# Two attention layers on one core: z of four items and the gate of two turned by TensorE, not by the DMA; smaller loads; both ends reordered

## The edit

The change does the following.

1. For the first four items (`EARLY = 4`), `z` is turned in float32 on PE into the bank `ps_g`; ACT writes `zt_hi` and DVE writes `zt_lo` from there. For the last two items (`LATE = 30`), the gate is written to the buffer of `z`, turned on PE into half of `ps_qv`, and split from there. The DMA transposes of these items are gone.
2. The first loads of `x` come one sequence at a time for four sequences; `w_emb` comes in four parts of 256 KB for each layer; the identity has a semaphore of its own. The q and v bias of layer 0 comes as one row of 2 KB and is added by a matmul with K=1 (`bias_ones`, `bias_row`) in place of a broadcast load and a DVE step.
3. `normalise_y` takes `(y - mean) * rstd` with `y_neg = -mean`, made before `rstd`, in place of `y * rstd + y_shift` with `y_shift = -mean * rstd`, made after it; `y_offset` on DVE is gone. The variance step of the first four items moves from POOL to DVE.
4. `first_steps` and `last_steps` of all engines have a new order, and `first_steps` covers three items more before the loop begins. The embedding product of layer 0 still stands before `project_qv(at(0), ...)` on PE.

The diff, cut to its core:

```diff
-    X_GROUPS = ((0, 1), (1, 1)) + tuple((i, 2) for i in range(2, B, 2))
+    X_VAR_ON_DVE = 4
+    EARLY = 4
+    LATE = LAST - 2
+    X_GROUPS = tuple((i, 1) for i in range(4)) + tuple((i, 2) for i in range(4, B, 2))
...
             def first_steps():          # SP queue
+                load_column_terms()
+                load_k_weights()
+                load_masks()
+                load_qv_weights()
                 store_mask_rows()
-                turn_z_high(at(0))
-                turn_z_low(at(0))
+                load_bias_rows()
...
             def last_steps():           # SP queue
                 store(at(25))
-                turn_g_low(at(30))
-                turn_g_high(at(30))
-                turn_g_high(at(31))
-                turn_g_low(at(31))
...
+            def turned_z_high(a):       # ACT
+                j, p = a.index, a.parity
+                act.wait_ge(z_turned, j + 1)
...
+                nc.scalar.activation(zt_hi[p][:, :], ps_g[:, :], ACT.Identity, bias=z_plus[:, 0:1]).then_inc(zt_hi_made, 1)
...
+            def turned_g_high(a):
+                j, p = a.index, a.parity
+                act.wait_ge(g_turned, j - LATE + 1)
+                act.wait_ge(o_done, j - 1)
+                nc.scalar.activation(gt_hi[p][:, :], turned_g_bank(a), ACT.Copy, scale=G_SCALE).then_inc(gt_hi_made, 1)
...
             def first_steps():          # ACT
+                load_group(0)
+                load_identity()
+                load_group(1)
+                load_group(2)
+                load_cond()
+                load_embedding(0, 0)
+                load_embedding(0, 1)
+                load_embedding(0, 2)
+                exp_table()
+                load_embedding(0, 3)
+                load_indicators()
                 x_normalise(at(0))
-                z_high(at(0))
-                later_loads(0)
+                load_group(3)
+                load_group(4)
+                load_rows(1)
+                turned_z_high(at(0))
                 cond_half_tanh()
                 k_weights_high(0)
...
             def normalise_y(a):         # POOL
-                pool.wait_ge(y_shift_ready, j + 1)
+                pool.wait_ge(y_rstd_ready, j + 1)
...
-                    last = pool.tensor_scalar(part(y_z[p], t), part(y_n[p], t), y_rstd[p][:, t:t + 1],
-                                              y_shift[p][:, t:t + 1], ALU.mult, ALU.add)
+                    last = pool.tensor_scalar(part(y_z[p], t), part(y_n[p], t), y_neg[p][:, t:t + 1],
+                                              y_rstd[p][:, t:t + 1], ALU.add, ALU.mult)
...
             def first_steps():          # DVE
                 fold_columns(0)
-                fold_columns(1)
                 x_statistics(at(0))
                 x_aggregate(at(0))
+                x_variance(at(0))
+                x_statistics(at(1))
+                x_offset(at(0))
                 mask_rows()
...
             def qv_weight_rows(l):      # PE
...
+                if l == 0:
+                    pe.wait_ge(consts_made, 1)
+                    pe.wait_ge(bias_in, 16)
+                    last = mm(qv_weight_row, bias_ones[:, :], bias_row[:, :], start=False, stop=True)
...
             def film_products(l):
-                pe.wait_ge(wemb_in[l], 16)
+                pe.wait_ge(wemb_in[l], 16 * EC)
                 pe.wait_ge(cond_silu, 1)
...
+            def turn_z(a):
+                j, p = a.index, a.parity
+                pe.wait_ge(z_ready, j + 1)
+                if j == 0:
+                    pe.wait_ge(ident_in, 16)
+                else:
+                    pe.wait_ge(zt_lo_made, j)
+                for t in range(T):
+                    for c in range(C):
+                        n = t * D + c * P
+                        last = turn(ps_g[:, n:n + P], z[p][:, n:n + P], ident[:, :])
+                last.then_inc(z_turned, 1)
...
             def first_steps():          # PE
                 k_weight_rows(0)
+                turn_z(at(0))
                 qv_weight_rows(0)
                 project_k(at(0))
-                unused_products()
+                turn_z(at(1))
                 film_products(0)
                 project_qv(at(0), 0)
                 project_qv(at(0), 1)
...
             def last_steps():           # PE
...
                 project_out(at(28), at(-1))
+                turn_g(at(30))
                 project_out_aside(at(29))
+                turn_g(at(31))
                 project_out(at(30), at(-1))
                 project_out_aside(at(31))
```

More of the change, by code:

```diff
@@ L213, in shifted, with varied, z_read, z_landed @@
             return (h_ready, j + 1) if j < SHIFT_ON_DVE else (h_late, j - SHIFT_ON_DVE + 1)
+        def varied(j):
+            return (x_ve_early, j + 1) if j < X_VAR_ON_DVE else (x_ve_ready, j - X_VAR_ON_DVE + 1)
+        def z_read(j):
+            return (z_turned, j + 1) if j < EARLY else (z_lo_ready, j - EARLY + 1)
+        def z_landed(j):
+            return 8 * (j - j % 2) + 16 - 8 * EARLY
+        def turned_g_bank(a):
+            return ps_qv[:, a.parity * BANK:(a.parity + 1) * BANK]
+        def x_variance_of(a, engine):
+            p = a.parity
+            return engine.tensor_scalar(x_ve[p][:, :], x_mv[p][:, 1:2 * T:2], Z_SCALE ** -2, EPS * Z_SCALE ** -2,
+                                        ALU.mult, ALU.add)
         def film_scale_of(a, engine):
@@ L242, in load_columns, with load_column_terms, load_k_weights, load_qv_weights @@
                      w_in[0].rearrange("(c p) n -> p c n", p=P)[:, :, first:first + n], sem)
[L244 to L249, removed]
+            def load_column_terms():
+                load(col[:, :], columns, col_in)
+            def load_k_weights():
+                load_columns(0, D, wk_in[0])
+            def load_qv_weights():
+                load_columns(D, 2 * D, wqv_in[0])
+            def load_masks():
+                load(m0r[:, :], mask0_row, mask_in)
+                load(m1r[:, :], mask1_row, mask_in)
+            def load_bias_rows():
+                load(bias_row[:, :], rows[0:1, 0:2 * D], bias_in)
+                load(row_b[0][:, bo:bo + D], rows[0, bo:bo + D].partition_broadcast(P), rows_in[0])
             def store_mask_rows():
@@ L385, in _ @@
             first_steps()
-            for s in range(13, 43):
+            for s in range(16, 43):
                 step(s)
@@ L405, in load_group, with load_identity, load_indicators, exp_table @@
                 load_sequences(*X_GROUPS[i], x_in[i])
[L407 to L437, removed]
+            def load_identity():
+                load(ident[:, :], identity, ident_in)
+            def load_indicators():
+                load(head_ind[:, :], indicators, const_in)
+            def exp_table():
+                act.wait_ge(consts_made, 1)
+                nc.scalar.activation(act_first[:, :], neg_half[:, :], ACT.Exp)
+            def load_embedding(l, c):
+                load(wemb[l][:, c * 2 * D:(c + 1) * 2 * D], w_emb[l, c * P:(c + 1) * P, :], wemb_in[l])
+            def load_out_weights(l):
+                load_chunked(wo_raw[l], w_out[l], C, wo_in[l])
+            def load_in_weights(l):
+                load_chunked(w_raw[l], w_in[l], C, wqv_in[l])
+            def load_rows(l):
+                load(row_b[l][:, :], rows[l].partition_broadcast(P), rows_in[l])
+            def load_cond():
+                load(cond[:, :], cond_t, cond_in)
+                load(m0c[:, :], mask0_col, cond_in)
+                load(m1c[:, :], mask1_col, cond_in)
             def cond_half_tanh():
@@ L626, in first_steps @@
                 x_normalise(at(6))
-                exp_k(at(4))
[L628 to L631, removed]
+                x_normalise(at(7))
+                z_high(at(6))
+                exp_k(at(3))
+                v_masked(at(4), 0)
+                load_embedding(1, 3)
+                v_masked(at(4), 1)
+                half_tanh(at(0))
+                z_high(at(7))
+                exp_k_turned(at(3))
+                g_high(at(0))
+                exp_q(at(3))
+                load_out_weights(1)
+                exp_k(at(4))
+                exp_k(at(5))
+                load_group(8)
+                exp_q_turned(at(3))
+                half_tanh(at(1))
+                exp_q(at(4))
+                v_masked(at(5), 0)
+                g_high(at(1))
+                exp_k_turned(at(4))
+                exp_q_turned(at(4))
+                v_masked(at(5), 1)
+                x_normalise(at(8))
+                z_high(at(8))
+                exp_q(at(5))
+                exp_k_turned(at(5))
+                exp_k(at(6))
+                v_masked(at(6), 1)
+                half_tanh(at(2))
+                v_masked(at(6), 0)
+                exp_q_turned(at(5))
+                g_high(at(2))
+                x_normalise(at(9))
+                z_high(at(9))
+                exp_k_turned(at(6))
+                load_group(9)
+                exp_k(at(7))
```

(99 more changed lines are left out.)

486 lines of the change are left out of this document (282 added, 204 removed).

## The program it belongs to

```python
# one layer; x (16, 256, 256) float32, emb (16, 512)
xn = layernorm(x) * ln_w + ln_b
q, k, v = xn @ Wq + bq, xn @ Wk + bk, xn @ Wv + bv        # Wq, Wk, Wv (256, 256)
k, v = masked(k, src_mask), masked(v, src_mask)
q = softmax(q, over the features of a head)
k = softmax(k, over the tokens)
att = einsum('bnhd,bnhl->bhdl', k, v)                      # per head, d x d
y = einsum('bnhd,bhdl->bnhl', q, att)
scale, shift = split(silu(emb) @ W_emb + b_emb, 2)         # W_emb (512, 512)
h = layernorm(y) * ln2_w * (1 + scale) + ...  + shift
x = x + silu(h) @ W_out + b_out
```

## Where the time went without the edit

| | kernel before |
|---|---|
| time, median of 3 (us) | 293.36 |
| span of the profiled execution (us) | 290.9 |
| PE busy (us, share of the span) | 259.5 (89%) |
| DVE busy | 261.8 (90%) |
| ACT busy | 217.9 (75%) |
| POOL busy | 222.5 (76%) |
| matmuls on PE | 2746 |
| chain that ended last, share of PE | 53% |
| the same, share of POOL | 21% |
| the same, share of "issue" | 13% |

### Its profile

The page is one execution under the profiler, slowest core; times in us unless marked ns, Lnnn a source line. Parts: engine busy times, 40 slices in busy tenths (PEclk is TensorE's granted clock), DMA queues, the critical chain, the costliest instruction groups (busy, mean ns, idle before and its releaser), DMA issues.

```text
span 290.9 us, 8968 instructions
## 1 busy us (share of the span) xinstructions
PE 259.5 (89%) x2746; PEld 186.0 (64%) x2746; DVE 261.8 (90%) x868; ACT 217.9 (75%) x497; POOL 222.5 (76%) x298
## 2 busy tenths in 40 slices
PE   0629979997999999999999999999999999999545
PEld 0315656664767676876667777777777777776433
DVE  4695768799999999999999999999999999889981
ACT  2654975786898778886799998999999999687230
POOL 2162956798999999999999989999999888574310
PEclk9998999999999999999999999999999999999997
DMA  6696695769698586666446876685955599795667
GB/s 209 178 230 127 173 261 103 168 144 220 149 214 156 126 114 114 116 112 128 108 110 125 130 122 114 122 135 130 121 125 125 136 165 166 141 195 139 159 147 235
DMA packets 91342, 43.59 MB, mean 150 GB/s; under 512 B 72032, under 2 KB 85408, under 8 KB 91296
## 3 DMA queue, kind: packets, MB, share of 16 engines
q1 hardware_dynamic: 84320, 34.90, 62.7%
q10 hardware_dynamic: 6976, 8.13, 9.5%
HBM read 21.94 MB, written 4.29 MB: 90 GB/s over the span
## 4 chain that ended last, share of the span: by engine, by line
PE 53%; POOL 21%; issue 13%; DVE 5%; DMA 4%; SPq 1%; ACT 1%; POOLq 0%; DVEq 0%; ACTq 0%
PE ps_qv L1543 20%; PE ps_k L1523 9%; PE ps_eo L1574 8%; PE ps_y L1666 6%; POOL x_all L815 4%; POOL y_z L784 4%; PE ps_eq L1619 3%; PE ps_eo L1561 3%; PE ps_eq L1638 3%; POOL y_rstd L759 3%; POOL x_rstd L750 2%; POOL x_ve L741 2%; POOL h_half L217 2%; POOL k_mask L772 1%; POOL h L222 1%
## 5 line engine op out<-in xcount | busy, mean ns | idle before, releaser
L1543 PE MATMUL ps_qv<-w_hi,zt_hi 128*128 128x512 f16 x128 | 49.0, 383 | 0.2 <-DVE q_sub L1115 0.2
L1543 PE MATMUL ps_qv<-w_lo,zt_hi 128*128 128x512 f16 x128 | 48.8, 381 | 0.0
L1543 PE MATMUL ps_qv<-w_hi,zt_lo 128*128 128x512 f16 x128 | 48.6, 379 | 0.0
L784 POOL TENSOR_SCALAR y_z<-y_n,y_rstd,y_shift 128x256 f32<-128x256 f32 x64 | 34.8, 553 | 14.5 <-DVE y_shift L1210 14.3
L815 POOL TENSOR_TENSOR x_all<-x_all,row_b 128x512 f32<-128x512 f32 x32 | 41.0, 1285 | 0.4 <-ACT z L483 0.4
L217 POOL TENSOR_TENSOR h_half<-y_z,film_ab 128x512 f32<-128x512 f32 x30 | 38.3, 1278 | 2.5 <-DMA film_ab<-film_rows 2.3
L483 ACT ACTIVATE z<-x_all,x_shift,x_rstd 128x256 f32<-128x256 f32 x64 | 34.8, 596 | 6.7 <-DVE x_shift L1049 6.5
L1523 PE MATMUL ps_k<-zt_hi,w_hi 128*128 128x256 f16 x128 | 34.9, 273 | 4.4 <-DVE w_lo L957 2.8
L1574 PE MATMUL ps_eo<-wo_hi,gt_hi 128*128 128x256 f16 x120 | 33.2, 277 | 5.5 <-DVE x_all L1250 3.6
L557 ACT ACTIVATE eq_t<-ps_eq 128x512 f32<-128x512 f32 x32 | 19.1, 597 | 23.2 <-PE ps_eq L1619 23.2
L222 POOL TENSOR_TENSOR h<-h_half,film_ab 128x512 f32<-128x512 f32 x28 | 35.7, 1275 | 0.1
(11 more groups left out here) (105 smaller groups left out, 696.4 us busy)
## 6 DMA issues: line engine op xcount, KB each, us to landing
film_ab<-film_rows SPq DMA_DIRECT2D x32, 256.0 KB, 3.5
m_row<-mask_rows SPq DMA_DIRECT2D x32, 128.0 KB, 4.0
out<-x_all SPq DMA_DIRECT2D x16, 256.0 KB, 3.3
x_all<-in_x ACTq DMA_DIRECT2D x7, 512.0 KB, 4.0
wemb<-in_w_emb ACTq DMA_DIRECT2D x2, 1024.0 KB, 6.9
w_raw<-in_w_in ACTq DMA_DIRECT2D x1, 768.0 KB, 4.6
x_all<-in_x ACTq DMA_DIRECT2D x2, 256.0 KB, 3.8
w_raw<-in_w_in SPq DMA_DIRECT2D x1, 512.0 KB, 5.6
```

The lines of the kernel that those rows point to most:

```text
L784: last = pool.tensor_scalar(part(y_z[p], t), part(y_n[p], t), y_rstd[p][:, t:t + 1], y_shift[p][:, t:t + 1], ALU.mult, ALU.add)
L1543: last = mm(part(ps_qv, t, BANK), zz[p][:, (t * C + c) * P:(t * C + c + 1) * P], w[l][:, c * W + D:(c + 1) * W], start=(n == 0), stop=(n = ...
```

## A guess before measuring

The prediction took the middle as bound by compute, PE and DVE both full, so gains come at the ends: 293.4 - 5 (front) - 4 (end) - 0.5 (normalise_y), about 284 us, range 279 to 291.

## Measured

New time over old: 0.968, so faster.

The kernel after takes 284.27 us (median; 283.88 to 285.62), the kernel before, with one more run of it on the same chip, 294.14 us (293.09 to 295.13). The ratio is 0.968, with a 95% interval of 0.964 to 0.972. The profiled execution after took 284.62 us, its span is 282.6 us. In this and the following sections the ratios, but not the medians and ranges, leave out executions that took over 1.5% longer than the fastest one of the same kernel.

What follows compares the result with a forecast made beforehand.

Steps and rivals of the forecast that it cites:

- the front: Start of the kernel: 5 to 7 us saved on waits, less the turns' cost on PE, net 5 us.
- the end: After the last gates: turn, copy and DVE step replace 4.56 us, projection of item 30 runs earlier; 4 us saved.
- the turning of z: First four items: PE turns cost about 0.44 us each, 1.8 us, half in idle time; z needs no DMA trip.
- The wait for the embedding weights: Front, PE before the conditioning products, 15.87 to 20.99 us: weights queue behind later work; earlier loading saves most of 5.13 us.
- The shorter path of normalise_y: In normalise_y: the shorter path gives perhaps 0.5 us.
- The other side: Early loads delay the first k projection, longer lists stall DVE and PE in nine items: near 298 us; slower by over 1%: 0.09.

## Afterwards

### Why the prediction was right on the time, and what it had wrong at the front and the end

The time came out as forecast, 284.27 us for 284, inside the range of 279 to 291. That PE would start its real work earlier, and that this gain would last to the end, was right. But two terms of the sum were off in size, and the reason given for the largest was only a part of what it took.

**The main cause.** The gain of 3.2% takes two things together: the new lists (the new order of steps and loads on every engine) and the turning of z on TensorE. With the turning added alone to the kernel before, the time was 1.007 of it; with everything of the change but the turning of z, 0.991; with all of it, 0.968. (The 1.007 includes the price of the places that the turns had in the old lists, where they moved the first k projection from 14.4 to 17.3 us; other places were not tried.) In the second of these the 0.9% do not come from the front: its k projection of item 9 starts at 89.1 us, where the kernel before has 87.8 and the kernel after 82.0; they came at the end, 29.8 us from the last k projection on instead of 32.6. What the two things do together shows on PE: it is busy for 17.75 of the first 25 us instead of 10.49, and the k projection of item 1 starts at 21.6 us instead of 27.2. From there to item 9 the kernel before takes 60.6 us and the kernel after 60.4, so the 5.6 us gained by item 1 are nearly all of the 5.8 at item 9. DVE, with PE the fullest engine of the kernel, stands still for 0.4 us instead of 6.9 us between 25 and 60 us. In the kernel before it waited there for PE (3.0 us), POOL (2.1) and ACT (1.3), while PE itself stood still for 1.7 us. So its gaps go with PE's late start; no run separates the two. Which of the many moves in the new lists is needed was not taken apart and stays open.

**The wait for the embedding weights.** The forecast took the 5.13 us in which PE stood before the conditioning products as most of the gain at the front, and put it down to the load of the embedding weights. That step failed in part: the wait was there, but its end alone was worth nothing: a second wait ended just behind it, and the early load held up another. In the kernel before, the products started at 20.99 us, when the weights had landed, and the low half of the q and v weights (the weights are split into two float16 halves), which the next products on PE need, was ready on DVE at 21.64. With the embedding weights asked for early in that kernel, PE no longer waited for them, but the low half came at 23.97 us, the q and v products at 24.1, the first k projection, behind a load of x that took 5.8 us instead of 3.9, came 2.3 us later, and the time was 1.006 of before. In the kernel after both come early, the products at 16.08 and the low half at 17.1 us. With the weights late again in the kernel after, the products started at 17.71 us after a wait of 3.0 us, the second k projection came 1.8 us later, and the time was 283.6 us for 284.3, no more. In the new lists a wait of that length is made good, or nearly, by item 9, where 0.4 us were left of it; two executions of the same front differ by 0.8 us there. So a microsecond of one wait on PE is not always one of the total: it counts when the next wait behind it ends earlier too.

The forecast also left out the clock. Just after the 5.13 us in which PE stood still, the conditioning products took 1.94 us at the lower level of the granted clock (0.50, 1.2 GHz); after the change they take 1.06 us at the higher (1.00, 2.4 GHz).

**The turning of z.** The forecast saw it as a cost of 1.8 us on PE and named the saved trip in passing. The trip is what matters among the new loads: with z of the first four items turned by the DMA in the new lists, the first two transposes landed 7.7 and 8.4 us after their issue, where they took 3.7 and 2.9 us in the kernel before, and the first k projection started at 19.4 us instead of 14.2. The forecast's remark that the transposes share the transfers with the embedding weights fits as well: the 1 MB of weights landed after 7.8 us beside the transposes of the kernel before and after 4.9 us in the kernel before with the turning on PE, though other loads had moved there as well. The Trainium skill's page "DMA: Bandwidth & Descriptors" says, under "Queues, rings and completion order", that each DMA engine takes packets in turn from every queue with work. The longer landings agree with that, but no trace here shows the turns packet by packet.

**The sizes.** The front gave 5.8 us up to item 9, for the forecast 5. The shorter path of normalise_y, put at 0.5 us, made the stretch from item 9 to 16 shorter by 2.2 us when it was added alone to the kernel before, of which 1.1 us were given back; the time fell by 0.3%, about 1 us. In the whole change that stretch is 1.5 us shorter, and 0.3 us are lost behind it. With 1.3 us at the end the profiles account for 8.3 us; the forecast summed 9.5, and the medians differ by 9.9. So it is partly luck that the total came within 0.3 us: the end was put 2.7 us too high, the two other terms 0.8 and about 1 us too low, and 1.6 us of the medians stand in no row.

**The end.** The forecast replaced the transposes of the last gates by turns on PE and put that at 4 us; 1.3 us came in the profiled execution; with the old end put back behind the new front the time rose by 1.6 us. The transposes of 2.45 us are gone as forecast, but the sum counted from the last gate, as if it came no later. DVE, busy for 9.96 of the 10 us from 260 to 270 us, starts on the gate of item 30 at 20.2 us after the last k projection starts, where it did at 18.7 us before. Then the turn of item 31 stands behind the projection of item 29, which took 2.56 us at the lower level of the granted clock (0.50 from 273 to 275.5 us, 1.2 GHz; PE had stood still for 2.57 us before the turn that precedes it). In the profiled execution with the embedding weights late, the same projection took 1.31 us at the higher level (1.00, 2.4 GHz), and the whole end was 29.8 us instead of 31.3. So the clock at that one projection decides 1.25 us of the end, and the gain there was 1.3 us in one of these executions and 2.8 in the other. That the turn of item 31 ahead of that projection would gain its 1.4 us was not tried.

**The other side.** The forecast's way to a slower kernel began with early loads that delay the first k projection. That is what happened once z went through the DMA again: it started at 19.4 us, and at item 9 that kernel was 1.3 us behind the kernel before. With TensorE's turning the projection started at 14.2 us, as before.

### What to carry to other kernels

Before a wait on one engine is counted as a saving, look for what the next steps of that engine need: if another wait ends within a microsecond behind the first, as here, removing the first alone gains nothing. Then look at the other full engine in the next 30 to 40 us: if its gaps don't close, the saving has not arrived. A reordering and a shorter path can each be worth little, or less than nothing, and pay together, so test both corners before either gets the credit, and see that the test's own places in the lists don't cost what it is to measure. And where loads are brought forward, a short transfer that stands in a chain can pay for it, as the transposes of item 0 did here; putting that step on an engine paid, putting it ahead of the loads was not tried.

### What the runs showed of the hardware

Two DVE subtractions of 128x512 with both operands in SBUF took 1.6 to 1.75 us each while POOL did additions of 128x512 (2.93 us for two, where one alone takes 1.27), and 0.69 us each beside a small operation of POOL, which then took 1.13 us instead of 0.70. Changing the DVE instruction from TENSOR_TENSOR to SCALAR_TENSOR_TENSOR changed nothing (3.27 and 3.26 us for the pair). Strictly one after another the four instructions would take 3.9 us, an estimate from twice 0.69 and twice 1.27; from the start of the first to the end of the last they took 3.48 us, so the lengths nearly fit the two engines taking turns, one instruction each. The Trainium skill's page "SBUF — State Buffer" says, under "Who interferes with whom", that a VectorE instruction with two SBUF inputs contends with a GpSimd instruction that reads SBUF, and, under "Summary: rules for kernel authors", that the second one to issue is blocked until the first finishes. The traces agree in the main; the four took 0.4 us less than full blocking would make. In the kernel before this put the end of the low half of the q and v weights at 21.64 us; in the kernel after, POOL's additions stand elsewhere, the pair starts 2.6 us earlier, takes 1.35 us and ends at 17.1 us.

With z turned by the DMA in the new lists, seven executions took from 288.9 to 294.2 us, the five shortest of them up to 292.9, where the four of the kernel after lay between 283.9 and 285.6 us. Why they spread wider stays open.
